# Two pre-norms taken from the preceding post-norm's variance in a twelve-layer decoder

**Trace summary.** How to read it: one execution, slowest core, us unless ns; L and a number is a source line. 1 busy time by engine, 2 the same in 40 slices (tenths; PEclk the granted TensorE clock), 3 DMA queues, 4 the chain that set the end, 5 groups by cost and what they waited for, 6 DMA issues and landing times.

```text
span 343.2 us, 5274 instructions; the slowest of 8 cores (340.5 to 343.2 us)
## 1 busy us (share of the span) xinstructions
PE 307.3 (90%) x1957; PEld 195.0 (57%) x1957; DVE 185.1 (54%) x394; ACT 169.2 (49%) x347; POOL 65.0 (19%) x85
## 2 busy tenths in 40 slices
PE   6898799999988799899998899988897897899887
PEld 2477688455453345564665668734454457546685
DVE  0744573575674767767685197249332118624452
ACT  1555543556434757666675455536742552233412
POOL 1552298006699000000000000000000017000000
PEclk9999999999999989999999999999999999899999
DMA  7995000000000000000000370000000000000000
GB/s 160 310 323 208 1 3 1 0 2 0 0 0 1 2 0 3 0 2 2 2 1 3 97 292 2 2 0 1 2 0 0 0 2 0 3 0 2 0 2 8
DMA packets 2329, 12.31 MB, mean 36 GB/s; under 512 B 512, under 2 KB 640, under 8 KB 1920
## 3 DMA queue, kind: packets, MB, share of 16 engines
q1 hardware_dynamic: 2304, 11.98, 11.0%
HBM read 11.91 MB, written 0.07 MB: 35 GB/s over the span
## 4 chain that ended last, share of the span: by engine, by line
PE 51%; issue 23%; DVE 12%; ACT 5%; POOL 4%; DMA 3%; SPq 1%; POOLq 0%; DVEq 0%; ACTq 0%
PE psum L778 5%; PE psum L1348 5%; PE psum L1329 3%; PE psum L1228 3%; PE psum L714 3%; PE psum L983 3%; PE psum L1409 3%; POOL big L1105 3%; DMA w_sb<-in_weights 3%; PE psum L727 2%; PE psum L221 2%; PE psum L1332 2%; PE psum L233 2%; PE psum L2067 2%; POOL big L1118 2%
## 5 line engine op out<-in xcount | busy, mean ns | idle before, releaser
L221 PE MATMUL psum<-ident 128*128 128x512 bf16 x192 | 51.0, 382 | 0.0
L1470 DVE TENSOR_REDUCE negmax<-psum 128x1 f32<-128x384 f32 (+3 forms) x48 | 28.6, 597 | 12.5 <-PE psum L1332 12.3
L983 PE MATMUL psum<-x_pad,w_sb 128*128 128x512 f32 x64 | 29.3, 598 | 0.5 <-DVE big L1055 0.5
L1437 ACT ACTIVATE expd<-psum,negmax 128x384 f32<-128x384 f32 (+3 forms) x41 | 21.1, 540 | 14.7 <-DVE negmax L1470 14.5
L221 PEld LDWEIGHTS psum<-ident 128*128 128x128 bf16 x192 | 18.6, 99 | 15.8 <-issue 1.1
L1775 POOL MEMSET big<- 128x4 f32 x1 | 0.1, 104 | 114.2 <-DVE x_pad L282 114.2
L778 PE MATMUL psum<-vals,probT 128*128 128x27 f32 (+7 forms) x148 | 20.5, 276 | 0.0
L824 DVE TENSOR_REDUCE smax<-psum 128x4 f32<-128x308 f32 x28 | 13.2, 472 | 12.4 <-PE psum L714 12.4
L778 PEld LDWEIGHTS psum<-vals,probT 128*128 128x128 f32 (+1 forms) x148 | 18.4, 191 | 2.1 <-issue 2.0
L714 PE MATMUL psum<-kheads,qT 128*128 128x308 f32 (+1 forms) x72 | 19.1, 383 | 0.3
L1105 POOL TENSOR_TENSOR big<-big 128x512 f32<-128x512 f32 x10 | 14.4, 1456 | 24.8 <-DVE big L1082 24.8
(11 more groups left out here) (383 smaller groups left out, 648.8 us busy)
## 6 DMA issues: line engine op xcount, KB each, us to landing
w_sb<-in_weights SPq DMA_DIRECT2D x1, 3264.0 KB, 11.6
w_sb<-in_weights SPq DMA_DIRECT2D x1, 2048.0 KB, 18.2
w_sb<-in_weights SPq DMA_DIRECT2D x1, 1104.0 KB, 21.5
w_sb<-in_weights SPq DMA_DIRECT2D x1, 896.0 KB, 9.5
w_sb<-in_weights SPq DMA_DIRECT2D x1, 832.0 KB, 23.0
w_sb<-in_weights SPq DMA_DIRECT2D x1, 720.0 KB, 24.0
w_sb<-in_weights SPq DMA_DIRECT2D x1, 704.0 KB, 11.4
ints_sb<-in_ints SPq DMA_DIRECT2D x1, 512.0 KB, 11.8
```

What stands on the lines that cost most here:

```text
L221: nc.tensor.matmul(bank[b].rearrange("p (n c) -> p n c", n=4), ident16[:, :], ident16[:, :].unsqueeze(1).broadcast_to([P, 4, P]), start=Tr ...
L983: nc.tensor.matmul(bank[n], w("l0f_w1", 512 * e + P * blk, 512 * e + P * blk + P), x_all, start=True, stop=True)\
L1437: ins = nc.scalar.activation(l1a_exp[u % 3][:, keys * n:keys * n + keys], bank[u % 3][:, keys * n:keys * n + keys], ACT.Exp, bias=negmax[u ...
L1470: nc.vector.tensor_reduce(negmax[u % 3][:, 0:nh], bank[u % 3][:, 0:nh * keys].rearrange("p (h k) -> p h k", h=nh), X, ALU.max, negate=True ...
```

**Old kernel.**

- device time, median of 3: 346.07 us (346.0 to 346.83)
- span of the profiled execution, slowest core: 343.2 us (cores 340.5 to 343.2)
- mean granted TensorE clock by core: 0.985 to 1.000
- busy: PE / DVE / ACT / POOL: 90% / 54% / 49% / 19%
- chain that ended last, by engine: PE 51%, issue 23%, DVE 12%, ACT 5%, POOL 4%, DMA 3%
- first and last start of the pre-norm's multiply (line 874, three times): 28.8 and 271.8 us

**Reference program.**

```python
def _layernorm(x, axis=-1, eps=1e-05):
    m = jnp.mean(x, axis=axis, keepdims=True)
    v = jnp.var(x, axis=axis, keepdims=True)
    return (x - m) / jnp.sqrt(v + eps)

x = _layernorm(x + L0_attn(x))                 # layer 0
x = _layernorm(x + L0_xattn(x, ctx))           # layer 1
...
x = _layernorm(x + L2_xattn(x, ctx, ctx, mask))  # layer 7
x = _layernorm(x + L2_ffn(x))                  # layer 8

def _L0_xattn_ref(x, context, g1, b1, ...):    # layer 1
    xn = _layer_norm(x, g1, b1)                # the same norm, times g1, plus b1
    q = xn @ Wq
    ...
def _L2_ffn_ref(x, ln_gamma, ln_beta, ...):    # layer 8
    h = (x - mu) * rsqrt(var + EPS) * ln_gamma + ln_beta
    z = silu(h @ w1 + fc1_bias) @ w2 + fc2_bias
    return x + 0.5 * z
```

**Patch.** The post-norm's result is x = c / sqrt(v + eps), with v the variance of the centred sum c and eps = 1e-5. It has mean 0 and variance v / (v + eps), so the pre-norm's result before gamma and beta is x / sqrt(v / (v + eps) + eps) = c / sqrt((1 + eps) v + eps^2). The diff takes this as Ln with scale 1 + eps and a bias column `eps_squared`, then Exp with scale -0.5, from the same `var`.

`tail_and_pre_act` puts, for each stream, the new Ln ahead of the post-norm's Ln, then the new Exp of all streams, then the post-norm's Exp. `pre_dve` now makes `resid` from `acc` (with the branch's bias for layer 0) by a multiply and a multiply-add, and runs ahead of `tail_dve`. The rounds of `pre_pe`, `pre_act` and the old `pre_dve` are gone, and TensorE waits for `x` only after the matmuls that read `resid`.

```diff
--- before.py
+++ after.py
@@ -172,6 +172,8 @@
 
         squares = sb("squares", [P, T])
         residual = sb("residual", [P, T])
+        pre_rstd = sb("pre_rstd", [P, T])
+        eps_squared = sb("eps_squared", [P, 1])
         batch = [stream(f"b{s}", x_all[:, W * s:W * s + W], W * s, W, squares[:, W * s:W * s + W], residual[:, W * s:W * s + W])
                  for s in range(2)]
         win = stream("late", window[:, :], 0, 2 * P, squares[:, 0:2 * P], residual[:, 0:2 * P])
@@ -195,12 +197,7 @@
             return batch if layer <= 5 else [win] if layer <= 8 else [own]
 
         def post_norm(layer):
-            if layer <= 5:
-                return layer + 1 + (layer >= 1)
-            return layer - 5 + (layer >= 8)
-
-        def pre_norm(layer):
-            return post_norm(layer) - 1
+            return layer + 1 if layer <= 5 else layer - 5
 
         def x_ready(eng, st, layer):
 
@@ -273,6 +270,36 @@
 
         def tail_act(act, layer, bias=None, src=None):
             norms_act(act, streams_of(layer), post_norm(layer), bias, src)
+
+        def pre_of(st):
+            return pre_rstd[:, st.col:st.col + st.width]
+
+        def tail_and_pre_act(act, layer, bias=None):
+
+
+            streams, k = streams_of(layer), post_norm(layer)
+            act.wait_ge(sig("padded"), 7)
+            for st in streams:
+                norm_act(act, st, k, bias)
+            for st in streams:
+                act.wait_ge(sig("var_" + st.name), k)
+                nc.scalar.activation(pre_of(st), st.var, ACT.Ln, bias=eps_squared[:, :], scale=1.0 + EPS).then_inc(sig("pre_" + st.name), 1)
+                norm_act_log(act, st, k)
+            for st in streams:
+                act.wait_ge(sig("pre_" + st.name), 1)
+                nc.scalar.activation(pre_of(st), pre_of(st), ACT.Exp, scale=-0.5).then_inc(sig("pre_" + st.name), 1)
+            for st in streams:
+                norm_act_rstd(act, st, k)
+
+        def pre_dve(dve, layer, gamma, beta, bias=None):
+            for st in streams_of(layer):
+                dve.wait_ge(sig("pre_" + st.name), 2)
+                dve.wait_ge(sig("norm_" + st.name), 3 * (post_norm(layer) - 1) + LOG)
+                if bias is None:
+                    chain(dve, "dve", nc.vector.tensor_tensor(st.resid, st.acc, pre_of(st), ALU.mult))
+                else:
+                    chain(dve, "dve", nc.vector.scalar_tensor_tensor(st.resid, st.acc, bias, pre_of(st), ALU.add, ALU.mult))
+                nc.vector.tensor_scalar(st.resid, st.resid, gamma, beta, ALU.mult, ALU.add).then_inc(sig("pre_normed"), 1)
 
         def norm_dve(dve, st, layer, bias, src):
             dve.wait_ge(sig("norm_" + st.name), 3 * (post_norm(layer) - 1) + RSTD)
@@ -372,6 +399,7 @@
             nc.gpsimd.memset(a_kv[:, 0:3], 0.0).then_inc(sig("padded"), 1)
             for i in range(2):
                 nc.gpsimd.memset(expd[i][:, :], 0.0).then_inc(sig("padded"), 1)
+            nc.gpsimd.memset(eps_squared[:, :], EPS * EPS).then_inc(sig("padded"), 1)
 
         def l0a_taps_pool(pool):
 
@@ -851,36 +879,14 @@
                     [("ctx_vals_kept", 1), ("ctx_ones", 3)],
                     "l0x_bout")
 
-        def pre_pe(pe, layer):
-            for st in streams_of(layer):
-                x_ready(pe, st, layer)
-                nc.tensor.matmul(st.acc, centre, st.x, start=True, stop=True).then_inc(sig("branch_" + st.name), 1)
-            if layer == 1:
-
-                for st in batch:
-                    norm_pe(pe, st, pre_norm(layer))
-            else:
-                norms_pe(pe, layer, pre_norm(layer))
-
         def act_copy(dst, src):
             return nc.scalar.activation(dst, src, ACT.Copy)
 
-        def pre_act(act, layer):
-            norms_act(act, streams_of(layer), pre_norm(layer))
-
-        def pre_dve(dve, layer, gamma, beta):
-            for st in streams_of(layer):
-                dve.wait_ge(sig("norm_" + st.name), 3 * (pre_norm(layer) - 1) + RSTD)
-                chain(dve, "dve", nc.vector.scalar_tensor_tensor(st.resid, st.acc, gamma, st.sq, ALU.mult, ALU.mult))
-                nc.vector.tensor_scalar(st.resid, st.resid, beta, None, ALU.add).then_inc(sig("pre_normed"), 1)
-
         def l0x_q_psum(s, n):
 
             return bank[2 * s + n].rearrange("p (n t) -> p n t", n=2)
 
         def l0x_pe(pe):
-            pre_pe(pe, 1)
-
             pe.wait_ge(sig("ctx_kept"), 4)
             for n in (2, 3):
                 out_pe(pe, n)
@@ -894,6 +900,8 @@
                     mm = nc.tensor.matmul(l0x_q_psum(s, n // 2)[:, n % 2, :], w("l0x_q", P * n, P * n + P), st.resid, start=True, stop=True)
                     if n % 2:
                         mm.then_inc(sig("cross_q_made"), 1)
+            for st in batch:
+                x_ready(pe, st, 1)
             cross_pe(pe, l0x, ctx_round_pe)
 
         def l0x_q_keep(eng, copy, s, n):
@@ -902,7 +910,6 @@
             return copy(qT[:, 2 * n:2 * n + 2, W * s:W * s + W], l0x_q_psum(s, n))
 
         def l0x_act(act):
-            pre_act(act, 1)
             for n in (2, 3):
                 out_act(act, n)
             for s in range(2):
@@ -910,7 +917,6 @@
             cross_act(act, l0x, ctx_round_act)
 
         def l0x_dve(dve):
-            pre_dve(dve, 1, vec("l0x_g1"), vec("l0x_b1"))
             for s in range(2):
                 l0x_q_keep(dve, nc.vector.tensor_copy, s, 1).then_inc(sig("l0x_q_kept_too"), 1)
             cross_dve(dve, l0x)
@@ -1811,7 +1817,7 @@
             nc.scalar.activation(expd[0][:, 0:2 * M], soft[0][:, 0:2 * M], ACT.Exp).then_inc(sig("l2x_kept"), 1)
             act.wait_ge(sig("l2x_products"), 3)
             nc.scalar.activation(probT[0][0:M, 0:WQ], bank[2][0:M, 0:WQ], ACT.Copy).then_inc(sig("l2x_kept"), 1)
-            tail_act(act, 7)
+            tail_and_pre_act(act, 7)
 
         def l2x_dve(dve):
             dve.wait_ge(sig("loaded_small"), 32)
@@ -1829,6 +1835,7 @@
             chain(dve, "dve", nc.vector.reciprocal(recip[:, 0, 0:2].unsqueeze(2), o[:, :, P:P + 1]))
             nc.vector.tensor_tensor(narrow_out[:, 0:2, :], o[:, :, 0:P], recip[:, 0, 0:2].unsqueeze(2).broadcast_to([P, 2, P]), ALU.mult)\
                 .then_inc(sig("l2x_divided"), 1)
+            pre_dve(dve, 7, vec("l2f_g"), vec("l2f_b"))
             tail_dve(dve, 7)
 
 
@@ -1856,13 +1863,13 @@
             nc.scalar.activation(l2f_out_c[:, :], bank[5], ACT.Copy, scale=0.5).then_inc(sig("l2f_out_kept"), 1)
 
         def l2f_pe(pe):
-            pre_pe(pe, 8)
             pe.wait_ge(sig("consts"), 7)
             keep_clock_up(pe, 2 * WARM_STEP, 6)
             pe.wait_ge(sig("pre_normed"), 3)
             for n in range(4):
                 nc.tensor.matmul(bank[n][:, 0:WQ], w1f[:, P * n:P * n + P], win.resid, start=True, stop=True).then_inc(sig("l2f_hidden"), 1)
 
+            x_ready(pe, win, 8)
             nc.tensor.matmul(win.acc, centre, win.x, start=True, stop=False)
             nc.tensor.matmul(win.acc, centre, win.x, start=False, stop=False)
             keep_clock_up(pe, 2 * WARM_STEP, 6)
@@ -1874,7 +1881,6 @@
             tail_pe(pe, 8)
 
         def l2f_act(act):
-            pre_act(act, 8)
             nc.scalar.preload_act_table_set("silu_and_others")
             for n in range(4):
                 act.wait_ge(sig("l2f_hidden"), n + 1)
@@ -1884,7 +1890,6 @@
             tail_act(act, 8, centred_b("l2f_b2"))
 
         def l2f_dve(dve):
-            pre_dve(dve, 8, vec("l2f_g"), vec("l2f_b"))
             tail_dve(dve, 8, centred_b("l2f_b2"))
 
 
@@ -2178,7 +2183,7 @@
             ctx_norm_act_rstd(act)
             out_act(act, 0)
             ctx_act(act)
-            tail_act(act, 0, centred_b("l0a_bout"))
+            tail_and_pre_act(act, 0, centred_b("l0a_bout"))
             out_act(act, 1)
             for f in (l0x_act, l0f_act, l1a_act, l1x_act, l1f_act, l2a_act, l2x_act, l2f_act, l3a_act, l3x_act, l3f_act):
                 f(act)
@@ -2190,6 +2195,7 @@
             ctx_norm_dve(dve)
             l0a_dve(dve)
             ctx_dve(dve)
+            pre_dve(dve, 0, vec("l0x_g1"), vec("l0x_b1"), centred_b("l0a_bout"))
             tail_dve(dve, 0, centred_b("l0a_bout"))
             ctx_late_dve(dve)
             for f in (l0x_dve, l0f_dve, l1a_dve, l1x_dve, l1f_dve, l2a_dve, l2x_dve, l2f_dve, l3a_dve, l3x_dve, l3f_dve):
```

**Forecast.** A serial chain across TensorE, ScalarE and VectorE, not any engine's throughput, was taken to bound the kernel around the change. 346.07 - 3.0 (layer 8) - 1.1 (layer 1) = 342.0 us; predicted 342.1, range 341.0 to 343.6.

**Effect.** The edit saved 0.88% of the run time.

The changed kernel took 343.22 us (median) beside 346.07 us for the kernel before: a ratio of 0.9912, 95% interval 0.9895 to 0.9929. Timed again on another occasion beside the kernel before it gave 0.9923 (0.9895 to 0.9951). By these ratios that is 2.7 to 3.0 us less, against the 4.1 us of the prediction's sum.

What follows compares the result with a forecast made beforehand.

Steps and rivals of the forecast that it cites:

- the prediction's sum: Both places together: 3.0 us at layer 8 and 1.1 us at layer 1 off 346.07, giving 342.0 us.
- hidden matmuls 3.0 us earlier: Layer 8: matmuls start at about 269.75 instead of 272.76 us, as the second round of norm operations goes.
- x is off the path there: Layer 8: the store of x moves behind the hidden matmuls and is first read after them; no cost.
- The pre Exp: Layer 8: follows the pre-norm's Ln at 267.53 and the post-norm's Ln (0.47 us), takes 0.42, ends near 268.88.
- The Silu table load: Layer 8: should end near 270.5 us, just when the first hidden block is ready.
- query matmuls 1.1 us earlier: Layer 1: query matmuls start at 29.45 instead of 30.57 us, after value operations ending at about 29.4.
- ScalarE's run of four Ln and an Exp: Layer 1: from variance at 24.24 us, four Ln of about 0.47 end near 25.2, first pre Exp near 25.6.
- VectorE's queue becomes the last wait at layer 1: Layer 1: four pre-norm operations (1.7 us) precede VectorE's other work, so most of the removed round is not gained.
- nothing downstream takes the shifts back, so both reach the end: After layers 8 and 1: nothing waits for a load or another engine, so 3.0 and 1.1 us reach the end.
- the strongest way to the other side: New idle before layer 1's query or layer 8's matmuls halves TensorE's clock: 5.7 us more, 347.7 us; slower: chance 0.02.

**Why the prediction was right in direction and high on the gain.**

The main cause of the measured outcome: two serial chains became shorter, by 3.1 us at layer 8 and 1.4 us at layer 1, on every core. With layer 8 alone changed the kernel took 342.99 us (ratio 0.9923), with layer 1 alone 345.37 us (0.9974), beside 346.18 us. The whole change took 343.22 us beside 346.07 us, and not the 341.6 us that 4.5 us would give. The change left TensorE idle for 1.9 us ahead of layer 1's query matmuls, and its clock fell there on 3 of 8 cores in one profile and 4 of 8 in the next. With that idle filled by dummy matmuls and nothing else altered, it fell there on none, and the kernel took 341.34 us, a ratio of 0.9859 where the change as it is had 0.9923 beside it. Four dummy matmuls in the idle of 0.9 us at the same place in the kernel before, whose clock didn't fall there, changed nothing (346.03 us beside 346.0).

- **Layer 8, said: hidden matmuls 3.0 us earlier.** Right. It was 3.1 us: 2.11 us from the first Ln to the matmuls instead of 5.23. The step that x is off the path there also held. The pre Exp started 0.73 us after the first Ln, and the sum had it at 0.93. The Silu table load ended at 272.36 us, 0.1 us ahead of the first Silu, so it too stayed off the path.
- **Layer 1, said: query matmuls 1.1 us earlier.** It was 1.4 us: 7.0 us from the first square to them, where it was 8.4. The larger mis-sized term, 0.2 us, is ScalarE's run of four Ln and an Exp, which was summed by whole durations (0.47 us each). They start 0.35 to 0.44 us apart, though each is shown as 0.47 long. The Trainium skill ("ScalarE: Activation LUTs", section "What ACT_TABLE_LOAD costs") says that back-to-back ACTIVATEs overlap by some 93 ns; the trace agrees, with 269.61 + 0.47 against the next start at 269.99, 0.09 us. The other 0.1 us lies in VectorE's queue: from its first pre-norm operation to the end of the last value operation it took 3.68 us (25.06 to 28.74), where the sum had 3.8. In the other direction the multiply-add with gamma and beta takes 0.41 us where the addition of beta alone had taken 0.35, the duration that the sum used.
- **Said: VectorE's queue becomes the last wait at layer 1, and most of the removed round is not gained.** Right. TensorE waited 1.88 us for the value tile's last operation. With the five value operations moved ahead of the two stores of x, the query matmuls came 0.8 us earlier still, and the kernel took 340.24 us beside 346.0 us, ratio 0.9834.
- **Said: nothing downstream takes the shifts back, so both reach the end.** This is the step that failed. The matmuls right behind the shortened wait took 5.38 us instead of 3.69 on the cores where the clock had fallen, which is 1.7 us, more than the 1.4 us that the wait had been shortened by. These cores gained nothing at layer 1.
- **Said, as the strongest way to the other side: the new idle of about 2 us makes TensorE run at half speed, at a cost of 5.7 us.** Half of the mechanism was real, and it was priced as all or nothing. It hit layer 1 only, on 9 of the 24 cores profiled with layer 1 changed (the whole change twice, layer 1 alone once), and cost these 1.7 us; layer 8's hidden matmuls took 1.99 us on every core, as before. It should have stood in the likeliest case, at a part of its price. The Trainium skill ("TensorE: Matmul & The Clock Gate", section "What's actually happening") has the throttled clock as TensorE's default and activity as what releases it. The trace agrees: on a core where the clock fell, a granted clock of 0.67 over the query matmuls after 1.84 us with TensorE idle, and 1.00 over them after as long a stretch filled with dummy matmuls.

How much of the time is lost by this is less sure than that it is. The mean span of a core, over all eight cores of every timing, was 0.9 us longer with the idle than with it filled; 1.7 us on four of eight cores would make 0.85. The time, that of the slowest core, was 2.2 us longer (0.9923 against 0.9859 of 346.18), which no single fall of 1.7 us explains. The mean granted clock points the same way. It was 0.990 for the changed kernel and 0.994 with the idle filled, 0.0034 apart. A core with one such fall and no other had 0.995, so falls at the query matmuls on 7 of the 16 profiled cores make some 0.0022 (an estimate); with so few cores the rest can be chance.

The cores that the clock left alone show the chains without it. Those with a mean clock of 1.000 had a span of 340.5 us in the kernel before (80 of 256 cores over its timings) and of 336.2 us with the idle filled (10 of 40): 4.3 us less, near the 4.5 us of the two chains. Of the changed kernel's 72 cores only two had 1.000.

Further half-clock stretches lie elsewhere. Some cores have one near 122, 295 or 315 us from the start: five in each of the two profiles of the changed kernel and none with its idle filled, but also three in the kernel before and five in that kernel with its idle filled. Whether they depend on the change, or fell so by chance, stays open. Others lie between 7 and 20 us, ahead of the changed code, and in seven of the eight profiles the slowest core was one of those that had them. In the first profile of the changed kernel it was a core that started its first square 3.7 us later than the earliest core did and fell to half clock again at 124 us, and not one of the three with slow query matmuls. The time is that of the slowest core, so a fall at the query matmuls shows in it, as a rule, only where it hits such a late core.

**What to carry to other kernels.**

A wait that is shortened on one engine is worth what the next wait leaves of it; look at what else that engine has queued behind the removed work, and move what nobody needs yet (here the stores of x) behind what somebody waits for. Removing a round also removes the matmuls of the round: ask how long TensorE is now without work, and price a fall of its clock at the matmuls right behind it, on a part of the cores. A run of short ScalarE operations should be summed by the distance of their starts, not by their durations.

**What the runs showed of the hardware that was not expected.**

The same program on eight cores of one chip had TensorE's clock fall after the same 1.9 us of idle on three or four cores and not on the others, and not on the same ones: cores 1, 2 and 6 in one run, cores 0, 3, 5 and 7 in the next. Each such fall made 16 matmuls last 5.0 us between the starts of the first and the last instead of 3.3, though the first of them still ran at the full clock: on one core the granted clock was 1.00 from 28.8 to 29.2 us and 0.50 from 30 to 32 us. After 0.9 to 1.1 us of idle at the same place it fell on none of 24 cores (the kernel before, layer 8 alone changed, and the value operations moved ahead of the stores of x).
